# Softmax shifts turned by VectorE and gathered by GpSimd, contexts read by ScalarE, and the first batch's projection in the last key tiles

### What does this kernel compute?

```python
Q, K, V = heads(layernorm(x) @ Wq + bq), heads(ctx @ Wk + bk), heads(ctx @ Wv + bv)
attn = softmax(scale * einsum("bhse,bhte->bhst", Q, K), axis=-1)   # 512 x 1024 for each head
o = einsum("bhst,bhte->bhse", attn, V)
x = x + tanh(g) * (merge_heads(o) @ Wo + bo)
```

### What was edited?

- VectorE turns the group's maxima itself, in blocks of 32 x 32; GpSimd copies the first eight rows of each of the four blocks side by side, then splits them in high and low. The keys' extra rows are -1 in place of 1, so nothing is negated. Two transfers carry the shift rows in place of four, and both heads of a group share one column range of the queries' buffer.
- The turn has no place in the bank rotation any more.
- ScalarE copies the turned contexts out of the bank, GpSimd raises the sums to the power -1 and multiplies; VectorE keeps this only for the last group.
- The first batch's head turns, projection, variance and layer norm stand in the last key tiles of the block, with no filling products there; VectorE copies the turned heads of that batch in place of ScalarE.
- The maxima lead by 28 products in place of 30.

```diff
+SQ = 32
...
+def contexts_read(l, g):
+
+    return (GROUP0[l] + g) // 2 + 1 - (l - 1)
...
-LEAD = HALVES + 14
+LEAD = HALVES + 12
 VALUES_LAG = 3
-
-TURN_LAG = 3
-NORMAL_AFTER = 2
 TAIL_HOLDS = 2
...
-        first = (b + 1) * batch * KT + CTX_SLOT + 3
+        first = NGROUPS[l] * KT - LEAD // HG + 1
+        assert first > (b + 1) * batch * KT + CTX_SLOT
         for i, step in enumerate([("heads", (b, c)) for c in range(EC[l])] + [("out", (b, i)) for i in range(2)]):
-            finish[first + FINISH_EVERY * i] = step
-        last = first + FINISH_EVERY * (EC[l] + 2)
+            finish[first + i] = step
+        last = first + EC[l] + 2
         finish[last] = ("variance", b)
         finish[last + NORMAL_LAG] = ("normalise", b)
-    later = []
...
-            if later and later[0][0] <= u:
-                steps.append(later.pop(0)[1])
-            if u > HALVES and u % HALVES == TURN_LAG:
-                turn("turn", u // HALVES - 1)
-            if u == total:
-                turn("turn", NGROUPS[l] - 1)
+            if u % HALVES == 0:
+                steps.append(("shift", u // HALVES - 1))
...
     def context(g):
         turn("context", g)
-        later.append((u + NORMAL_AFTER, ("normal", *steps[-1][1:])))
-
-    def normal_now():
-        while later:
-            steps.append(later.pop(0)[1])
+        steps.append(("normal", *steps[-1][1:]))
...
-            if u == total and LEAD + HG * (sl - 1) >= total:
+            if u == total and LEAD + HG * (sl - 1) >= total and sl not in finish:
...
-        Qc = [g_a[0][0][:, 2 * (KQ_BUFS - 1):, :]] + [g_a[0][1][:, HG * i:HG * (i + 1), :] for i in range(KQ_BUFS - 1)]
+        Qc = [g_a[0][0][:, 2 * (KQ_BUFS - 1), :]] + [g_a[0][1][:, HG * i, :] for i in range(KQ_BUFS - 1)]
...
-        mxg = [r.take([HG * QT]) for _ in range(2)]
-        shn = [r.take([P]) for _ in range(2)]
+        mxg = [r.take([SQ]) for _ in range(2)]
+        mxt = [r.take([SQ]) for _ in range(2)]
+        mxq = r.take([P])
         shp = [[r.take([P], F32R) for _ in range(SHIFT_ROWS)] for _ in range(2)]
+        ctx_sums = [r.take([QT * 2 * HG * (max(dh for _, dh, _ in ATT.values()) + 1)]) for _ in range(2)]
...
             def shift_load(l, g):
                 gi = GROUP0[l] + g
                 sp.wait_ge(max_lo, gi + 1)
-                for h in range(HG):
-                    for i in range(SHIFT_ROWS):
-                        row = h * HALF_P + i
-                        sp.dma_start(Qc[gi % KQ_BUFS][row:row + 1, h].bitcast(F32).rearrange("o (q n) -> o q n", n=P),
-                                     shp[gi % 2][i][h * QT:(h + 1) * QT, :].bitcast(F32)).then_inc(shift_ld[gi % KQ_BUFS], 16)
+                for i in range(SHIFT_ROWS):
+                    sp.dma_start(Qc[gi % KQ_BUFS][i:i + HALF_P + 1:HALF_P].bitcast(F32).rearrange("h (q n) -> h q n", q=QT),
+                                 shp[gi % 2][i][0:HG * QT].bitcast(F32)).then_inc(shift_ld[gi % KQ_BUFS], 16)
...
+            def shift_rows(l, g, shifts, contexts):
                 gi = GROUP0[l] + g
+                pool.wait_ge(max_lo, shifts)
+                if contexts:
+                    pool.wait_ge(norm_ready, contexts)
...
-                    if step[0] == "turn":
+                    if step[0] == "shift":
                         gi = GROUP0[l] + step[1]
-                        pool.wait_ge(max_neg, gi + 1)
-                        ch.link(pool.tensor_copy(shp[gi % 2][0][0:HG * QT, :], shn[gi % 2][0:HG * QT, :]))
-                        pool.tensor_tensor(shp[gi % 2][1][0:HG * QT, :], shn[gi % 2][0:HG * QT, :], shp[gi % 2][0][0:HG * QT, :].bitcast(F32),
-                                           ALU.subtract).then_inc(max_lo, 1)
-                        if KQ_BUFS <= step[1] + 3 < NGROUPS[l]:
-                            shift_rows(l, step[1] + 3)
+                        pool.wait_ge(max_tr, gi + 1)
+                        if gi >= 2:
+                            pool.wait_ge(shift_ld[(gi - 2) % KQ_BUFS], 16 * SHIFT_ROWS * ((gi - 2) // KQ_BUFS + 1))
+                        for r in range(P // SQ):
+                            ch.link(pool.tensor_copy(mxq[0:HG * QT, r * SQ:(r + 1) * SQ], mxt[gi % 2][r * SQ:r * SQ + HG * QT, :]))
+                        ch.link(pool.tensor_copy(shp[gi % 2][0][0:HG * QT], mxq[0:HG * QT]))
+                        shifts = gi + 1
+                        pool.tensor_tensor(shp[gi % 2][1][0:HG * QT], mxq[0:HG * QT], shp[gi % 2][0][0:HG * QT].bitcast(F32), ALU.subtract).then_inc(max_lo, 1)
+                    elif step[0] == "score" and step[2] == CLEAR_SLOT and KQ_BUFS <= step[1] + 3 < NGROUPS[l]:
+                        shift_rows(l, step[1] + 3, shifts, contexts)
+                    elif step[0] == "normal" and step[1] < NGROUPS[l] - 1:
+                        _, g, _ = step
+                        n, dh = (GROUP0[l] + g) // 2, ATT[l][1]
+                        b, h0 = g // (ATT[l][0] // HG), (g % (ATT[l][0] // HG) - 1) * HG
+                        pool.wait_ge(ctx_read, contexts_read(l, g))
+                        dst = xn[:, b * QT:(b + 1) * QT, h0 * dh:(h0 + 2 * HG) * dh].rearrange("p q (h e) -> p q h e", h=2 * HG)
+                        sums = context_sums(l, n)
+                        contexts = n + 1
+                        ch.link(pool.tensor_tensor(rsum_p, sums[:, :, :, dh], bc(minus_one[:, 0:1].unsqueeze(2), [P, QT, 2 * HG]), ALU.pow))
+                        pool.tensor_tensor(dst, sums[:, :, :, 0:dh], bc(rsum_p.unsqueeze(3), [P, QT, 2 * HG, dh]), ALU.mult).then_inc(norm_ready, 1)
                     elif step[0] == "variance":
                         inverse_deviation(2 * l + 1, [step[1]])
+                        pool.wait_ge(rstd_ready, B * (2 * l + 1) + step[1] + 1)
...
-                    elif step[0] == "turn":
+                    elif step[0] == "normal" and step[1] < NGROUPS[l] - 1:
                         _, g, place = step
-                        gi = GROUP0[l] + g
-                        act.wait_ge(max_tr, gi + 1)
-                        if gi >= 2:
-                            act.wait_ge(shift_ld[(gi - 2) % KQ_BUFS], 16 * HG * SHIFT_ROWS * ((gi - 2) // KQ_BUFS + 1))
-                        act.activation(shn[gi % 2][0:HG * QT, :], bank[TURN_BANKS[place % 3]][0:HG * QT, 0:P], ACT.Copy, scale=-1.0).then_inc(max_neg, 1)
+                        k = (GROUP0[l] + g) // 2
+                        act.wait_ge(pv_tr, k + 1)
+                        if k >= 2:
+                            act.wait_ge(norm_ready, k - 1)
+                        turned = bank[TURN_BANKS[place % 3]].rearrange("p (q h e) -> p q h e", q=QT, h=2 * HG)
+                        act.activation(context_sums(l, k), turned[:, :, :, 0:dh + 1], ACT.Copy).then_inc(ctx_read, 1)
...
-                    elif step[0] == "heads":
+                    elif step[0] == "heads" and step[1][0] == B - 1:
...
-                    if kind == "turn":
-                        return max_neg, GROUP0[l] + what + 1
+                    if what < NGROUPS[l] - 1:
+                        return ctx_read, contexts_read(l, what)
...
-                def turn_max(g, place):
-                    gi = GROUP0[l] + g
-                    pe.wait_ge(max_fin, gi + 1)
-                    pe.wait_ge(*bank_read(place))
-                    pe.transpose(bank[TURN_BANKS[place % 3]][0:HG * QT, 0:P], mxg[gi % 2], ident[:]).then_inc(max_tr, 1)
...
+                for i in range(2):
+                    ins = dve.memset(mxg[i][:, HG * QT:], 0.0)
+                ch.link(ins)
...
-                        dve.tensor_reduce(mxg[gi % 2], mxh[gi % 2], AX.X, ALU.max).then_inc(max_fin, 1)
+                        dve.tensor_reduce(mxg[gi % 2][:, 0:HG * QT], mxh[gi % 2], AX.X, ALU.max).then_inc(max_fin, 1)
+
+                def turn_max(g):
+                    gi = GROUP0[l] + g
+                    dve.wait_ge(max_fin, gi + 1)
+                    if gi >= 2:
+                        dve.wait_ge(max_lo, gi - 1)
+                    dve.transpose(mxt[gi % 2], mxg[gi % 2]).then_inc(max_tr, 1)
...
-                    elif step[0] == "normal":
+                    elif step[0] == "shift":
+                        turn_max(step[1])
+                    elif step[0] == "heads" and step[1][0] < B - 1:
+                        _, (b, c), place = step
+                        dve.wait_ge(ctxT_mm, CTX_BANKS0[l] + b * EC[l] + c + 1)
+                        dve.tensor_copy(xnT[0:n, c, b * CH:(b + 1) * CH], bank[TURN_BANKS[place % 3]][0:n, :]).then_inc(ctxT_ready, 1)
+                    elif step[0] == "normal" and step[1] == NGROUPS[l] - 1:
```

More of the change, by code:

```diff
@@ L101 @@
 COPY_SLOT = 1
+CLEAR_SLOT = 1
 CTX_SLOT = 4
-FINISH_EVERY = 2
 XN0 = {s: s * NT for s in range(8)}
@@ L295, in build @@
         rstd = sb("rstd", [P, NT])
-        minus_half = sb("minus_half", [P, NT])
+        minus_half, minus_one = sb("minus_half", [P, NT]), sb("minus_one", [P, 1])
         tgx = sb("tgx", [P, 4])
@@ L373, in build @@
```

(40 more changed lines are left out.)

18 lines of the change are left out of this document (6 added, 12 removed).

### What does the profiler show before the change?

How to read it: one execution, slowest core, us unless ns; L and a number is a source line. 1 busy time by engine, 2 the same in 40 slices (tenths; PEclk the granted TensorE clock), 3 DMA queues, 4 the chain that set the end, 5 groups by cost and what they waited for, 6 DMA issues and landing times.

```text
span 1187.9 us, 17076 instructions
## 1 busy us (share of the span) xinstructions
PE 1054.0 (89%) x6429; PEld 601.9 (51%) x6429; DVE 783.8 (66%) x1448; ACT 492.1 (41%) x722; POOL 206.3 (17%) x251
## 2 busy tenths in 40 slices
PE   8788958999989878996899998997989997999998
PEld 4233433444434448993344444444778785344445
DVE  5979778888788232555588886824545555688616
ACT  2642430667667501110157674772212211067452
POOL 4556410111110020004111111101300402011000
PEclk9989976899999958998779999999989999689799
DMA  6779701013310516961512231101443440100001
GB/s 209 242 250 332 250 26 61 21 40 121 110 39 12 160 49 227 361 240 51 173 37 47 61 100 29 35 2 36 134 150 106 129 141 2 31 11 12 1 28 35
DMA packets 79571, 121.79 MB, mean 103 GB/s; under 512 B 10125, under 2 KB 53296, under 8 KB 79482
## 3 DMA queue, kind: packets, MB, share of 16 engines
q1 hardware_dynamic: 59782, 79.41, 21.8%
q10 hardware_dynamic: 18932, 39.10, 9.3%
q0 software_dynamic: 768, 2.10, 0.6%
HBM read 92.45 MB, written 27.81 MB: 101 GB/s over the span
## 4 chain that ended last, share of the span: by engine, by line
PE 60%; DVE 26%; DMA 4%; issue 4%; ACT 3%; POOL 2%; ACTq 0%; SPq 0%; DVEq 0%; POOLq 0%
DVE arena L2116 13%; PE bank L1451 11%; PE bank L1411 11%; PE bank L1635 11%; PE st_bank L1563 3%; PE bank L1575 3%; PE st_bank L1436 3%; DMA kparts<-arena 2%; PE bank L1218 2%; PE st_bank L1635 2%; PE st_bank L1368 2%; DVE xn L1746 2%; PE bank L1481 2%; PE bank L1417 1%; DVE bnst L1726 1%
## 5 line engine op out<-in xcount | busy, mean ns | idle before, releaser
L2116 DVE TENSOR_REDUCE arena<-bank 128x1 f32<-128x512 f32 x640 | 400.2, 683 | 66.4 <-PE bank L1411 66.3
L1098 ACT ACTIVATE arena<-st_bank 128x1024 f32<-128x1024 f32 x320 | 316.1, 1022 | 159.9 <-PE st_bank L1436 158.5
L1411 PE MATMUL bank<-g_a 64*128 64x512 f32 x480 | 185.2, 519 | 12.3 <-DVE arena L2116 2.9
L1451 PE MATMUL bank<-arena,vaug 128*9 128x256 f32 (+2 forms) x2560 | 175.1, 392 | 1.7 <-ACT arena L1098 1.7
L1411 PEld LDWEIGHTS bank<-g_a 64*128 64x128 f32 x480 | 75.9, 200 | 122.1 <-DVE arena L2116 83.6
L1635 PE MATMUL bank<-g_a,g_w 128*128 128x512 f32 x512 | 120.3, 396 | 4.3 <-DVE g_w L2320 3.2
L1436 PE MATMUL st_bank<-g_a 64*128 64x512 f32 x480 | 116.9, 443 | 0.0
L1635 PEld LDWEIGHTS bank<-g_a,g_w 128*128 128x128 f32 x512 | 97.7, 192 | 26.1 <-DVE g_w L2320 3.6
L1451 PEld LDWEIGHTS bank<-arena,vaug 128*9 128x9 f32 (+2 forms) x2560 | 56.6, 93 | 80.5 <-issue 42.7
L1411 PE MATMUL bank<-g_x,g_a 64*128 64x512 f32 x160 | 64.2, 531 | 9.5 <-DVE arena L2116 4.3
L1436 PEld LDWEIGHTS st_bank<-g_a 64*128 64x128 f32 x480 | 61.3, 191 | 6.6 <-issue 0.5
(11 more groups left out here) (301 smaller groups left out, 1400.3 us busy)
## 6 DMA issues: line engine op xcount, KB each, us to landing
arena<-in_glu_w SPq DMA_DIRECT2D x39, 512.0 KB, 3.4
arena<-kv_table SPq DMA_DIRECT2D x11, 1024.0 KB, 8.1
ctxT<-in_glu_w ACTq DMA_DIRECT2D x22, 512.0 KB, 6.6
arena<-in_w SPq DMA_DIRECT2D x20, 512.0 KB, 6.0
kparts<-arena ACTq DMA_DIRECT2D x12, 512.0 KB, 5.6
arena<-in_w ACTq DMA_DIRECT2D x12, 512.0 KB, 3.5
xnT<-kv_table SPq DMA_DIRECT2D x5, 1024.0 KB, 7.6
g_a<-kparts SPq DMA_DIRECT2D x24, 192.0 KB
```

What stands on the lines that cost most here:

```text
L1098: act.activation(prob[sl % PROBS], st_bank[sl % 2][:], ACT.Exp, scale=scale).then_inc(exp_ready, 1)
L1411: pe.matmul(bank[TURN_BANKS[place % 3]], Qc[gi % KQ_BUFS][rows, hh, qt * P:(qt + 1) * P], Kc[gi % KQ_BUFS][rows, half * CH:(half + 1) * CH ...
L1451: ins = pe.matmul(bank[7][at:at + dh + 1, 0:D], vaug[l][:, b * KT + 2 * m + i, h0 + hh, :], tiles[:, a], start=(m == 0 and i == 0), stop=( ...
L2116: dve.tensor_reduce(mxh[gi % 2][:, col, hf:hf + 1], bank[TURN_BANKS[place % 3]], AX.X, ALU.max).then_inc(max_red, 1)
```

### How fast was the old version?

| | before |
|---|---|
| median of 3 runs | 1185.84 us (1185.82 to 1187.46) |
| the profiled execution's own time / its span | 1189.92 us / 1187.9 us |
| TensorE (PE) busy | 1054.0 us (89%), 6429 products |
| VectorE (DVE) busy | 783.8 us (66%), 1448 instructions |
| ScalarE (ACT) busy | 492.1 us (41%) |
| GpSimd (POOL) busy | 206.3 us (17%) |
| maxima on VectorE, L2116 | 640 of 683 ns, 400.2 us; idle before them 66.4 us |
| exponentials on ScalarE, L1098 | 320 of 1022 ns, 316.1 us; idle before them 159.9 us |
| split of the maxima on GpSimd, L858 and L859 | 40 of 283 ns and 40 of 448 ns |
| inverse deviation on GpSimd, L812 (power, 128x4) | 16 of 1039 ns |
| chain that ended last | PE 60%, DVE 26%, DMA 4%, ACT 3%, POOL 2% |

### What was expected?

The prediction took VectorE's reductions and TensorE's refilling of three banks to share the bound in the attention blocks. Its terms summed as 13 + 8 + 20 - 9 + 3 = 35 us saved, so 1151 us, range 1140 to 1168.

### Did it help?

Faster: a run takes 4.2% less time than it did.

The changed kernel takes 1138.15 us (median of 4 runs, 1136.54 to 1143.52) against 1186.65 us (median of 4, 1185.82 to 1197.37): 48.5 us less, ratio 0.9579 with a 95% interval of 0.9516 to 0.9642. The profiled execution took 1138.46 us, its span is 1136.6 us.

The account below looks back on a forecast made before the run.

Parts of the forecast that it names:

- In three layers 20 us leave the middle.: First batch's projection mid-block: 7 to 8 us lost in layer 1's stretch, so 20 us saved over three layers.
- The projection's return in the tails: Block tails, VectorE idle: TensorE's share of the moved work replaces only short holds; 3 us each return, 9 us.
- The turn of the maxima off TensorE: Attention loop: turn leaves the bank rotation, 0.35 us of its 0.60 us back in about 37 groups, 13 us.
- The contexts: Context turns in the loop: VectorE's reciprocal and product leave, half a microsecond in each of 17 places, 8 us.
- The shorter lead (maxima 28 products ahead of the scores in place of 30): Attention blocks: two maxima less of lead save 1 us per layer, 3 us.
- The rival, GpSimd too slow for the next score: GpSimd's work delays shift rows: 1.4 us in each of 40 groups, ending at 1207 us; held unlikely, slower 0.05.

### Why was the prediction wrong?

The forecast was 35 us less than before, 1151 us, with 1140 as its lower end; 1138.15 us was measured, 48.5 us less. The direction was right. What failed is the sizing: the price of the first batch's projection in the middle of the block was put at 20 us and was 29 to 31 us, and the turn of the maxima was priced in the loop alone, while the larger part of its price lay behind the loop. The shorter lead may have been worth more than its term too.

The main cause of the gain is that the loop in which TensorE makes score products into three banks and VectorE reduces them to maxima was freed of other work. Here a loop is the phase of a block in which maxima are made, a tail what follows up to the last exponential, and "blocks" the attention of blocks 1 to 3 in one execution of a kernel. In one execution of each kernel the loops took 502.6 us before and 447.4 us after, 55.1 us less, while the tails behind them stayed within 0.9 us, because the 10.5 to 13.8 us that the projection adds there are about what the turn's last wait and what follows it no longer take (13.9 us, see below). The largest part of those 55 us, 29 to 31 us, is the first batch's projection and layer norm leaving the loop: with only this placement put back the loops took 29.0 us more, with only this placement changed in the kernel before 30.9 us less. Net of its cost in the tails it is 19.9 us of the blocks by the first and 15.8 us by the second.

Step by step:

- "In three layers 20 us leave the middle." This step failed by its size. It measured one stretch of block 1, found 7 to 8 us and took it for all three. Block 1 does lose 7.9 us, but block 2 loses 10.1 and block 3 11.1 us. Block 2's projection has two head chunks and a bias, and two groups of value products of the kernel before lie 8.62 us apart there, where a plain pair of key tiles takes 2.69 us. The projection of two tiles stands in between; the first took 2.08 + 0.71 us in a stretch with a granted clock of 0.57, the second 1.13 + 0.69 us at 1.00:

```profile
719.17 1.69 PE L1451 MATMUL bank<-arena,vaug 128*17 128x256 f32 x16
720.79 2.08 PE L1481 MATMUL bank<-wo,xnT 128*128 128x256 f32 x4
722.79 0.71 PE L1483 MATMUL bank<-bo,onesf 1*128 1x256 f32 x2
...
723.44 1.13 PE L1481 MATMUL bank<-wo,xnT 128*128 128x256 f32 x4
...
724.50 0.69 PE L1483 MATMUL bank<-bo,onesf 1*128 1x256 f32 x2
...
727.79 1.06 PE L1451 MATMUL bank<-arena,vaug 128*17 128x256 f32 x16
```

In block 3 the granted clock of the kernel before was at its lower level, 0.50 or 1.2 GHz, for 12 us around the projection:

```profile
1106.00:1110.00 4.00, 3.10 (x14) 1.53 (x12) 2.93 (x5) 1.29 (x2) 0.28 (x1) 0.82 0.00 0
1110.00:1114.00 4.00, 4.00 (x23) 1.87 (x21) 0.73 (x2) 1.02 (x1) 0.45 (x2) 0.50 0.01 2
1114.00:1118.00 4.00, 4.00 (x12) 2.02 (x11) 1.86 (x4) 0.71 (x1) 0.00 (x0) 0.50 0.00 0
1118.00:1122.00 4.00, 3.97 (x24) 1.77 (x24) 3.08 (x10) 1.29 (x2) 1.15 (x2) 0.50 0.00 0
```

- The projection's return in the tails, forecast at 3 us for each block and 9 us in all, was 1.2, 6.1 and 3.1 us, 10.5 us in all, in the changed kernel, and 13.8 us in the kernel before with only the placement changed. The sum came out near, though not block by block.
- The turn of the maxima off TensorE, forecast at 13 us and all of it in the loop, lay mostly elsewhere. With it alone put back on TensorE the kernel took 1151.68 us, 13.5 us more. The blocks of its traced execution took 21.4 us more, 7.4 us of it in the loops and 13.9 us in the tails. In the loop VectorE's turn took 0.21 us, where 0.1 to 0.15 us had been estimated, and TensorE's turn had lost most of its 0.60 us by the lead of 28 alone: a pair of key tiles with it took 2.92 us there, a plain one 2.69. The last turn of each block makes TensorE stand 1.5 us and more for VectorE's last reduction just where no maxima are left to make; in block 3 the clock fell within 2 us behind it and the tail took 8.3 us more. The forecast had no term for the tail's head, though the wait stands in the trace of the kernel before, in all three blocks:

```profile
1127.00 0.27 PE L1423 MATMUL bank<-ident,arena 128*8 128x128 f32 x1 [1.50 <-DVE arena L2121]
```

- The contexts (read by ScalarE and normalised by GpSimd in place of VectorE), forecast at 8 us, were worth 5.7 us in the blocks, which whole times don't show (1138.99 us with them alone put back). Part of their price belonged to the turn: one on VectorE costs the loop 0.75 us more than one on the other engines while the turn is on TensorE, and 0.42 us more once it is not. The 0.75 us come from two kernels that differ in the placement and in the number of transfers too.
- The shorter lead (maxima 28 products ahead of the scores in place of 30), forecast at 3 us, was worth 9.6 us of the blocks by the one execution with the lead put back to 30, 4.6 us of it in block 3's tail where the clock fell; whether that fall belongs to the lead is not shown. In the kernel before, it brings nothing (ratio 0.9974, 0.9946 to 1.0003): TensorE waits 4.4 us there for the four transfers of the shift rows, and the tails and last parts take 3.3 us more.
- The rival, GpSimd too slow for the next score, did not come about: its power over 16 sums took 2.90 us, the whole context 3.4 us, and the shift rows were on their way before it began:

```profile
265.55 1.06 SPq L698 DMA_DIRECT2D g_a<-arena  x2
...
266.27 2.90 POOL L874 TENSOR_TENSOR arena<-arena,minus_one 128x16 f32<-128x16 f32 x1 [0.75 <-ACT arena L1106]
...
269.25 0.41 POOL L875 TENSOR_TENSOR xn<-arena 128x128 f32<-128x128 f32 x1
```

Undone one at a time, the parts add up to 21.4 + 19.9 + 9.6 + 5.7 = 56.6 us of the blocks' 54.3 us. By the medians of whole runs the turn is 13.5, the placement 11.5 and the contexts 0.8 us, and the lead 7.9 us by its one run; that adds up to 33.7 us of 48.5. The two ways of reading differ by about 8 us for the turn and for the placement. A trace is one execution, the stage ahead of the blocks alone scatters by 7 us, and the kernel before had medians between 1186.65 and 1192.32 us from one set of runs to another. So the order of turn and placement is not settled, nor is the size of any part to better than a few microseconds. That the two together are the larger part of the gain holds by both readings, 41.3 of 54.3 us and, barely, 25.0 of 48.5 us.

### What carries over to other kernels?

Where two engines hand each other buffers in a tight loop, whatever else stands in that rotation is paid for by both; look for the stretch in which one of them is idle anyway and put it there. Price such a move in every block that has it, since sizes and the clock differ, and look at the edges too: a step that costs 0.2 us inside the loop can stop an engine for 1.5 us at its end. And a shorter lead is worth something only once the chain it must cover is short enough.

### What did the runs show of the hardware?

- Around block 3's projection of the first batch TensorE's granted clock fell to 0.50 in the kernel before, in it with the lead of 28, in it with only the placement changed, in both kernels with the projection in the middle, with the turn put back on TensorE and with the lead of 30; it held at 1.00 in the changed kernel and in the one with contexts on VectorE, by one execution of each. In the kernel before it fell for a few microseconds in blocks 1 and 2 too (0.57 from 323 to 327 us and from 719 to 723 us). Ahead of the fall in block 3 stood idle time of TensorE in some of them and 6 us of full work in two, with the lead of 30 and with only the placement changed. The Trainium skill, in "TensorE: Matmul & The Clock Gate" under "Why this matters for your kernels", warns of a fall of the clock after a long idle gap of TensorE between bursts of products. The kernel before agrees ahead of block 3, where TensorE stood idle for 8.3 us from 1002.6 us and the clock went from 1.00 to 0.50 within that gap. The waits ahead of the falls around the projection were of 1.6 us and less, and in the kernel with the turn put back a wait of 1.6 us stood at the head of all three tails, with a fall in blocks 1 and 3 and none in block 2; what decides there stays open.
- GpSimd's power takes 1.04 us for 4 values in each of 128 partitions and 2.90 us for 16; from these two an estimate is 0.155 us for one more value, and 0.4 us besides. Copying 8 x 32 values takes it 0.20 us, 8 x 128 with a cast 0.28 us. The Trainium skill, in "Perfetto Trace Analysis" under "GPSIMD Engine Instruction", calls GpSimd's spans unreliable and prefers the spacing of starts; the product behind the power starts 2.98 us after it (266.27 and 269.25 us), so here they agree.
